# x2 a round later, last batches in two pairs, padding on three queues, fewer fillers

**Profile.** The page is one execution under the profiler, slowest core; times in us unless marked ns, Lnnn a source line. Parts: engine busy times, 40 slices in busy tenths (PEclk is TensorE's granted clock), DMA queues, the critical chain, the costliest instruction groups (busy, mean ns, idle before and its releaser), DMA issues.

```text
span 197.2 us, 6595 instructions
## 1 busy us (share of the span) xinstructions
PE 157.3 (80%) x2525; PEld 123.7 (63%) x2525; DVE 108.0 (55%) x277; ACT 79.4 (40%) x188; POOL 83.6 (42%) x149
## 2 busy tenths in 40 slices
PE   7576948798888888988878897856659898999950
PEld 2253615677676676767766776533339898988940
DVE  1666443767678796679687643564012443543530
ACT  0434567455445554454445544220023343444410
POOL 8737037000000750678025666143010755766770
PEclk9969987999999999999999999978886999999995
DMA  4856553579900000110003001105595748757310
GB/s 147 289 216 201 168 188 108 175 232 382 312 9 3 3 3 3 59 59 3 0 5 113 3 3 58 55 27 207 196 295 183 244 172 263 256 189 251 118 39 13
DMA packets 18031, 25.89 MB, mean 131 GB/s; under 512 B 2366, under 2 KB 11456, under 8 KB 18000
## 3 DMA queue, kind: packets, MB, share of 16 engines
q1 hardware_dynamic: 16016, 21.71, 32.9%
q0 software_dynamic: 1408, 3.22, 4.7%
q10 hardware_dynamic: 576, 0.54, 0.8%
HBM read 10.23 MB, written 4.69 MB: 76 GB/s over the span
## 4 chain that ended last, share of the span: by engine, by line
PE 64%; DVE 14%; issue 8%; ACT 4%; POOL 4%; DMA 3%; SPq 1%; POOLq 0%; DVEq 0%; ACTq 0%
PE bankU L1020 17%; PE bankC L1147 8%; DVE rden L701 6%; PE bankA L880 5%; PE bankU L1161 4%; PE bankX L1161 4%; PE bankX L1043 3%; PE bankA L941 3%; PE bankX L1050 3%; POOL out L470 3%; DVE attnT L708 2%; PE bankC L919 2%; DMA x_sb<-in_x 2%; PE bankX L1046 2%; PE bankX L1045 2%
## 5 line engine op out<-in xcount | busy, mean ns | idle before, releaser
L693 DVE TENSOR_REDUCE mcol<-bankA 128x8 f16<-128x1024 f32 x32 | 39.0, 1219 | 12.6 <-PE bankA L941 12.6
L1020 PE MATMUL bankU<-prob,v_sb 128*32 128x128 f32 x512 | 26.5, 279 | 10.4 <-DVE attnT L708 10.4
L558 ACT ACTIVATE prob<-bankC 128x1024 f32<-128x1024 f32 x32 | 32.7, 1022 | 3.9 <-PE bankC L951 2.6
L441 POOL DMA_INDIRECT sorted_rows<-token_row,slot x16 | 16.1, 1007 | 29.1 <-DVE slot L773 19.6
L851 DVE TENSOR_SCALAR qk_st<-bankC,qk_st 128x128 f32<-128x128 f32 x40 | 12.2, 346 | 26.3 <-PE bankC L1147 26.3
L1020 PE MATMUL bankU<-prob,one_sb 128*32 128x128 f32 x512 | 25.7, 273 | 0.0
L470 POOL DMA_INDIRECT out<-qk_st x20 | 19.8, 991 | 6.1 <-issue 6.1
L1147 PE MATMUL bankC<-qk_st 128*128 128x128 f32 x160 | 22.2, 283 | 0.2 <-ACT qk_st L615 0.2
L1020 PEld LDWEIGHTS bankU<-prob,v_sb 128*32 128x32 f32 x512 | 12.7, 109 | 13.2 <-DVE attnT L708 12.7
L1147 PEld LDWEIGHTS bankC<-qk_st 128*128 128x128 f32 x160 | 20.2, 199 | 0.6 <-ACT qk_st L615 0.6
L701 DVE RECIPROCAL rden<-bankU 128x128 f32<-128x128 f32 x16 | 15.3, 958 | 8.5 <-PE bankU L1020 8.4
(11 more groups left out here) (129 smaller groups left out, 303.1 us busy)
## 6 DMA issues: line engine op xcount, KB each, us to landing
qk_st<-experts SPq DMA_DIRECT2D x20, 322.0 KB, 3.1
qk_st<-sorted_rows SPq DMA_DIRECT2D x20, 132.0 KB, 2.6
experts<-in_wexp SPq DMA_DIRECT2D x8, 258.0 KB, 4.8
qk_st<-k_part SPq DMA_DIRECT2D x16, 128.0 KB, 2.1
qk_st<-q_part SPq DMA_DIRECT2D x16, 128.0 KB, 2.1
experts<-in_wexp SPq DMA_DIRECT2D x8, 256.0 KB, 4.8
x_sb<-in_x SPq DMA_DIRECT2D x4, 256.0 KB, 6.1
ctx_sb<-in_ctxT SPq DMA_DIRECT2D x4, 256.0 KB, 6.3
```

Source lines behind the costliest of these rows:

```text
L441: pool.indirect_dma_start(sorted_dram, bass.IndirectOffsetOnAxis(ap=slot[:, b:b + 1], axis=0), token_row[:, b, :], None, bounds_check=NROW ...
L558: act.activation(prob[:, b % 2, s], bankC[:, s], ACT.Exp, scale=SCALE).then_inc(exp_done, 1)
L693: dve.tensor_reduce(mcol[:, b % 2, 2 * SLOT * n:2 * SLOT * (n + 1)].rearrange("p (i w) -> p i w", i=2)[:, :, 0:NG], bankA2[:].rearrange("p ...
L1020: ins = pe.matmul(bankU[SLOT * g:SLOT * g + SLOT, at:at + T], v_sb[:, b, g, i, :] if weights is None else weights, prob[:, b % 2, s], star ...
```

**Old kernel.**

| | before |
|---|---|
| time, median of 3 runs (us) | 197.32 (197.28 to 198.41) |
| the profiled execution's own time (us) | 198.97 |
| span of the profiled execution (us) | 197.2 |
| TensorE matmul busy | 157.3 us, 80% of the span |
| VectorE busy | 108.0 us, 55% |
| ScalarE busy | 79.4 us, 40% |
| GpSimd busy | 83.6 us, 42% |
| granted TensorE clock, 100 to 116 us / 132 to 144 us / 160 to 180 us | 1.00 / 0.78 / 1.00 |

**Reference program.**

```python
x = x + tanh(g_xattn[0]) * attention(layernorm(x), ctx, ctx)   # 16 heads, softmax over 128 keys
def ffn(x):                                                    # on layernorm(x)
    logits = xf @ gate_w.T + gate_b
    top1 = argmax(logits, axis=-1)
    for e in range(8):
        h = relu(xf @ w1[e].T + b1[e])                         # 128 -> 512
        y = h @ w2[e].T + b2[e]                                # 512 -> 128
        out = out + where((top1 == e)[:, None], y, 0)
x = x + tanh(g_ffn[0]) * ffn(layernorm(x))
```

**Patch.** x2 of batch i-4 is made at the head of round i, ahead of the scores, where x2 of batch i-3 was made behind the first `times_v`; the transpose of the row maxima goes behind `times_v`, and ScalarE's evictions are ordered to match. The last four batches form groups of two and two (three and one before). Of the eight paddings SyncE issues four, ScalarE two and GpSimd two, where SyncE and ScalarE issued four each; GpSimd's stand ahead of its last scatters. SyncE reads the rows of two blocks before its first loads, then of three, then of five at a time, where it read five each time. Of the filler matmuls ahead of the blocks 18 and 6 stay of 20 and 16.

```diff
@@ -55,7 +55,7 @@
 
 
 
-GROUPS = [(0, 4), (4, 8), (8, 12), (12, 15), (15, 16)]
+GROUPS = [(0, 4), (4, 8), (8, 12), (12, 14), (14, 16)]
 LOOP_GROUPS = 3
 SEED_ROUND, CHOOSE_ROUND, RANK_ROUND, PLACE_ROUND = 7, 8, 9, 10
 
@@ -74,7 +74,7 @@
 V_BO, V_GB, V_GAIN = 0, D, D + NE
 NVEC = V_GAIN + 2
 
-BUSY_AT_START, BUSY_BEFORE_ROWS, BUSY_BEFORE_BLOCKS = 14, 20, 16
+BUSY_AT_START, BUSY_BEFORE_ROWS, BUSY_BEFORE_BLOCKS = 14, 18, 6
 
 
 def program(nc, x, ctxT, vecs, wexp, b2r, constf, consth, out):
@@ -223,7 +223,7 @@
             sem(n) for n in ("std2_done", "rst2", "nmr2_done", "xn2_pool", "xn2_act", "xn2_dve"))
         route, onehot_done, rank_mm, slot_done, count_mm, pad_rows, block_rows = (
             sem(n) for n in ("route", "onehot_done", "rank_mm", "slot_done", "count_mm", "pad_rows", "block_rows"))
-        scattered, spare_init, padded = (sem(n) for n in ("scattered", "spare_init", "padded"))
+        scattered, spare_init, padded, padded_pool = (sem(n) for n in ("scattered", "spare_init", "padded", "padded_pool"))
         blk_in = [sem(f"blk_in{n}") for n in range(NBUF)]
         w_in = [sem(f"w_in{n}") for n in range(WBUF)]
         bT_mm, bT_ev, h_mm, h_act, h_dve, y_mm, res_done, out_done = (
@@ -264,7 +264,7 @@
 
             return engine.If(first_rows(kind, SURE, 1)[0] < SPARE)
 
-        def pad_regions(queue, engine, e0, e1):
+        def pad_regions(queue, engine, e0, e1, padded):
 
             queue.wait_ge(pad_rows, 1)
             queue.wait_ge(fill_done, 1)
@@ -315,7 +315,7 @@
             sp.wait_ge(fill_done, 1)
             sp.dma_start(sorted_dram[SPARE:SPARE + 128, :], fill[:]).then_inc(spare_init, 16)
 
-            pad_regions(sp, mybir.EngineType.SP, 0, NE // 2)
+            pad_regions(sp, mybir.EngineType.SP, 0, 4, padded)
 
 
             sp.wait_ge(ld_exp, 32 * NE)
@@ -338,7 +338,7 @@
                 sp.dma_start(wblk[:, k % WBUF, :], experts[:, bass.ds(row // REGION, 1), 0:WCOPY]).then_inc(w_in[k % WBUF], 16)
 
 
-            AT_ONCE, AHEAD = SURE // 4, 1
+            STARTS, AHEAD = [0, 2, 5, 10, 15, SURE], 1
 
             def load_blocks(k0, k1):
                 rows = dict(zip(range(k0, k1), first_rows(mybir.EngineType.SP, k0, k1 - k0)))
@@ -346,15 +346,16 @@
                     for k in range(AHEAD):
                         load_weights(k, rows[k])
                     sp.wait_ge(spare_init, 16)
-                    sp.wait_ge(padded, 16 * NE)
+                    sp.wait_ge(padded, 16 * 6)
+                    sp.wait_ge(padded_pool, 16 * 2)
                     sp.wait_ge(scattered, 16 * NB)
                 for k in range(k0, k1):
                     load_block(k, rows[k])
                     if k >= AHEAD:
                         load_weights(k, rows[k])
 
-            for k0 in range(0, SURE, AT_ONCE):
-                load_blocks(k0, k0 + AT_ONCE)
+            for k0, k1 in zip(STARTS, STARTS[1:]):
+                load_blocks(k0, k1)
             with more_blocks(sp, mybir.EngineType.SP):
                 load_blocks(SURE, NBLK)
 
@@ -437,7 +438,7 @@
                     elif k == LOOP_GROUPS:
                         pool.wait_ge(xn2_act, b - GROUPS[k][0] + 1)
                     else:
-                        pool.wait_ge(xn2_dve, 1)
+                        pool.wait_ge(xn2_dve, b - GROUPS[k][0] + 1)
                     pool.indirect_dma_start(sorted_dram, bass.IndirectOffsetOnAxis(ap=slot[:, b:b + 1], axis=0),
                                             token_row[:, b, :], None, bounds_check=NROWS - 1,
                                             oob_is_err=False).then_inc(scattered, 16)
@@ -453,6 +454,7 @@
                     pool.tensor_scalar(experts[:, :, W_B2:WCOPY], experts[:, :, W_B2:WCOPY],
                                        tg[:, 1:2], 0.0, ALU.mult, ALU.add).then_inc(b2g_done, 1)
             scatter(LOOP_GROUPS)
+            pad_regions(pool, mybir.EngineType.Pool, 6, NE, padded_pool)
             scatter(LOOP_GROUPS + 1)
 
             def residual_b2(k):
@@ -575,38 +577,41 @@
                 act.activation(raw[:, b, :], bankX[:, 384:384 + NE], ACT.Copy).then_inc(raw_ev, 1)
 
             for i in range(1, NB + 1):
-                ev_mT(i - 1)
+                if i >= 4:
+                    ev_x2(i - 4)
                 if i == 1:
+                    ev_mT(0)
                     k_hi_part(3)
                     ev_xnT(3)
                 if i >= 2:
                     exps(i - 2, 1)
-                if i >= 3:
-                    ev_x2(i - 3)
+                    ev_mT(i - 1)
+                if i >= 4:
+                    ev_raw(i - 4)
                 exps(i - 1, 0)
                 if i == 1:
                     v_hi_part(3)
                     q_hi_part(3)
-                if i >= 3:
-                    ev_raw(i - 3)
             exps(NB - 1, 1)
-            ev_x2(NB - 2)
-            ev_raw(NB - 2)
+            ev_x2(NB - 3)
+            ev_raw(NB - 3)
 
             def std_x2(k):
                 act.wait_ge(agg2, GROUPS[k][1])
                 act.activation(std2[:, cols(k)], mv2[:, cols(k), 1], ACT.Sqrt, bias=eps_col[:]).then_inc(std2_done, 1)
 
             std_x2(LOOP_GROUPS)
-            ev_x2(NB - 1)
-            ev_raw(NB - 1)
-            std_x2(LOOP_GROUPS + 1)
+            ev_x2(NB - 2)
+            ev_raw(NB - 2)
             act.wait_ge(nmr2_done, 1)
             for b in bats(LOOP_GROUPS):
                 act.activation(token_row[:, b, 0:D], token_row[:, b, D:2 * D], ACT.Identity,
                                bias=nmr2[:, b:b + 1], scale=rstd2[:, b:b + 1]).then_inc(xn2_act, 1)
-
-            pad_regions(act, mybir.EngineType.Activation, NE // 2, NE)
+            ev_x2(NB - 1)
+            ev_raw(NB - 1)
+            std_x2(LOOP_GROUPS + 1)
+
+            pad_regions(act, mybir.EngineType.Activation, 4, 6, padded)
 
             def ev_bT(k):
                 act.wait_ge(bT_mm, k + 1)
@@ -810,17 +815,18 @@
             choose(2)
             finish_attention(NB - 2, 2)
             x2_stats(NB - 3)
-            x2_stats(NB - 2)
-            finish_attention(NB - 1)
             own_logits(3)
             choose(3)
             own_norm2(3)
+            finish_attention(NB - 1)
             place(3)
+            x2_stats(NB - 2)
             x2_stats(NB - 1)
             own_logits(4)
             choose(4)
-            dve.tensor_scalar(token_row[:, NB - 1, 0:D], token_row[:, NB - 1, D:2 * D], mv2[:, NB - 1, 0:1], rstd2[:, NB - 1:NB],
-                              ALU.subtract, ALU.mult).then_inc(xn2_dve, 1)
+            for b in bats(4):
+                dve.tensor_scalar(token_row[:, b, 0:D], token_row[:, b, D:2 * D], mv2[:, b, 0:1], rstd2[:, b:b + 1],
+                                  ALU.subtract, ALU.mult).then_inc(xn2_dve, 1)
             dve.wait_ge(count_mm, 1)
             dve.wait_ge(rank_mm, 5)
             dve.tensor_tensor(steer[:, NBLK:NBLK + NE], bankU[:, 0:NE], cf[:, C_REG:C_REG + NE], ALU.add).then_inc(pad_rows, 1)
@@ -1027,7 +1033,7 @@
                 pe.wait_ge(ld_half, 16)
                 pe.wait_ge(gbias_done, 2)
                 if b >= 3:
-                    pe.wait_ge(raw_ev, b - 2)
+                    pe.wait_ge(x2T_ev, b - 2)
                 pe.transpose(bankX[:, 0:T // 2].bitcast(F16), mcol[:, b % 2, :], ident_h).then_inc(mT_mm, 1)
 
 
@@ -1047,6 +1053,7 @@
 
             def gate(b):
                 pe.wait_ge(x2T_ev, b + 1)
+                pe.wait_ge(mT_ev, min(NB, b + 4))
                 pe.matmul(bankX[:, 384:384 + NE], x2T[:, b % 2, :], gate_c[:], start=True, stop=True).then_inc(raw_mm, 1)
 
 
@@ -1087,38 +1094,40 @@
             project_v(3)
             project_q(3)
             for i in range(2, NB):
+                if i >= 4:
+                    residual(i - 4)
                 scores_and_shifted(i, 0, i - 2)
+                times_v(i - 2, 0)
                 max_T(i - 1)
-                times_v(i - 2, 0)
-                if i >= 3:
-                    residual(i - 3)
                 if i >= RANK_ROUND and (i - RANK_ROUND) % CB == 0:
                     rank((i - RANK_ROUND) // CB, False)
                 scores_and_shifted(i, 1, i - 1)
-                if i >= 3:
-                    gate(i - 3)
+                if i >= 4:
+                    gate(i - 4)
                 times_v(i - 2, 1)
 
+            residual(NB - 4)
             shifted(NB - 2, 1)
             max_T(NB - 1)
             times_v(NB - 2, 0)
-            residual(NB - 3)
             shifted(NB - 1, 0)
+            gate(NB - 4)
             rank(2, False)
-            gate(NB - 3)
             times_v(NB - 2, 1)
             shifted(NB - 1, 1)
-            keep_busy(3, bankA[1], ident_h, ch[:, 0:384])
+            residual(NB - 3)
+            keep_busy(2, bankA[1], ident_h, ch[:, 0:384])
+            gate(NB - 3)
             times_v(NB - 1, 0)
+            times_v(NB - 1, 1)
             residual(NB - 2)
+            keep_busy(2, bankA[1], ident_h, ch[:, 0:384])
             gate(NB - 2)
```

(8 more changed lines are left out.)

**After the run.** The edit saved 2.6% of the run time.

| | before | after |
|---|---|---|
| time, median of 10 runs (us) | 197.81 (196.19 to 203.73) | 195.66 (191.31 to 200.19) |
| ratio to before, 95% interval | | 0.9735 (0.965 to 0.982) |
| span of the profiled execution (us) | 197.2 | 193.8 |

0.0265 of 197.3 us are 5.2 us, and 3.6 to 6.9 us by the interval; the medians of all ten runs lie only 2.15 us apart.

The account below looks back on a forecast made before the run. The prediction saw TensorE and VectorE's attention chain taking turns in the loop, with waits behind it and before the first block. From 197.3 us it took 3 (loop), 1 (pairs) and 0.5 (start): 192.8 us, range 189.8 to 196.4.

Parts of the forecast that it names:

- terms for the loop: In the loop, x2's four matmuls at the round's head fill TensorE's wait for attnT: 0.25 us net over twelve rounds, 3 us.
- for the pairs: Behind the loop, groups of two take the choice of batches 12 and 13 ahead of the last attention: 1 us gained.
- the one for the start: Before the first block, two rows first and ten fewer fillers, less GpSimd's paddings and a lower clock: 0.5 us gained.
- The price forecast for it: In each round, the late transposed maxima's eviction stands open before the next scores: 0.28 us, some 0.5 with hand-overs.
- the choice of batches 12 and 13: Behind the loop, it moves ahead of the last attention, with the square root's table load there too; 1 us gained is net.
- the 2 us that two rows and fewer fillers were to give: Before the first block, SyncE's two rows first and ten fewer fillers would give 2 us, cut to 0.5 by paddings and clock.
- The way to the other side: Scatters land 3 us later, exposed eviction eats the loop's gain, first blocks run longer at low clock: 200 us; over 1% slower 0.08.

**Why the prediction was right, and where its terms were off.**

The forecast of 192.8 us, 4.5 us less than before, was right in direction, and the ratio to before gives 5.2 us (3.6 to 6.9). The median of ten runs, 195.66 us, lies in the range of 189.8 to 196.4, near its upper end, and only 2.15 us below that of before. That the sum came so near is in part luck: its terms for the loop and for the pairs were too small, and the one for the start was too large. The times of the parts do not split the gain either (the loop's part alone 2.9% faster, the pairs alone 2.5%, the whole change 2.65%), so the shares below are read from the traces.

**The main cause is the loop, and it is the one that was named.** TensorE waited 9.8 us in 14 rounds for VectorE's normalised attention; after the change it waits 0.5 us, because the four matmuls of x2 of an earlier batch run meanwhile. With the loop's part alone the ratio was 0.9715 (0.957 to 0.986). From the seventh to the fourteenth reciprocal of the softmax sums, seven rounds, the four kernels with the loop's part took 36.48 to 36.50 us and three with the loop of before 39.48 to 39.49. With x2 only made a batch later, at its old place, the wait stayed at 0.77 us a round, so the slack of a batch is not what takes it away. That leaves the place at the head, where the trace shows x2's matmuls beside the reciprocal; moving x2 without the transposed maxima, or these without x2, was not tried. The price forecast for it is there too: the eviction of the transposed maxima, now late, leaves TensorE idle for 0.41 us in a round, where some 0.5 us was forecast.

**Its size, 0.25 us a round and 3 us in all, was too small.** A plain round fell from 5.51 to 5.19 us, by 0.32. Two kinds of round gained more. Where VectorE places a group between reciprocal and normalising, attnT comes later still, and x2 now covers that as well: 5.85 to 5.37 us. And the first of the rounds that were counted, 5.51 us, fell to 4.71, since no x2 falls into it any more. From the first to the fourteenth reciprocal the changed kernel gained 3.74 us (72.54 to 68.80), and 4.89 us (to 67.65) in the run that had the start of the blocks as before; a pause of TensorE of 1.0 us in an early round, which no other engine ended, makes up most of the difference between the two.

**The pairs behind the loop, forecast at 1 us, are worth twice that.** The reason was right: the statistics of the last batch no longer stand behind a long wait for a rank (0.77 us where it was 1.95). From the last reciprocal to the last one-hot it takes 5.78 us (121.67 to 127.45) where it took 7.67 (122.99 to 130.66). What was overcharged is the choice of batches 12 and 13, which with the square root's table load (1.28 us) now stands ahead of the last reciprocal, from 118.44 to 121.67: the last reciprocal came no later for it, 11.38 us behind the fourteenth (110.29 to 121.67) where it was 11.63 (111.36 to 122.99), since the last products with v now stand ahead of x2 of batch 14 and the choice runs beside them. The whole stretch fell by 2.14 us, and by 2.87 us with the pairs alone. The Trainium skill, "ScalarE: Activation LUTs", section "What ACT_TABLE_LOAD costs", gives about 1283 ns for the load and about 1380 ns for a drain with it; the trace agrees with the load, and the activation behind it started 1.30 us after the load began (118.44 to 119.74), with the one ahead of it ended 0.01 us before, so the measured price here is the load alone.

**The start of the blocks, forecast at 0.5 us, shows no gain.** From the last one-hot choice of experts to the end the traces show 66.54 us before and 66.35 after, and 66.30 with the old start in the changed kernel. Over all kernels, the three with the new paddings and reads took 66.35 to 68.60 us there and the five with the old ones 64.26 to 66.54. Of the 2 us that two rows and fewer fillers were to give, the reads gave 0.7 us: the first weights were issued 8.89 us behind the last one-hot where it was 9.60. About 0.4 us of that went to the paddings of GpSimd, behind which the last scatter was issued 2.6 us later (6.28 us behind the last one-hot where it was 3.66, and 4.24 with the loop's part and the pairs but the old paddings) and held up the first load of a block. In the end the first transpose comes 0.91 us earlier, and the blocks then take 0.72 us longer, their first 5 us at a granted clock of 0.50 where it was 0.84. With the start's part alone the two were 1.23 us and 3.29 us.

The way to the other side that the prediction named (late scatters, the exposed eviction, a low clock) is there in all three parts. The last scatter came nearly the 3 us later that were named, but only 0.4 us of it reached the first load; the eviction gives back 0.4 us of the 0.7 us won in a plain round; and with the low clock the blocks took 0.7 us longer in the changed kernel and 3.3 us longer with the start's part alone.

**What to carry to other kernels.**

When two engines hand a tile back and forth, look for work of an earlier iteration that is ready when the wait begins, and price what has to move behind it: here 0.7 us of wait a round became 0.4 us of another. Size such a term by kind of round, since the rounds with extra work on the other engine gain most. Count fillers twice, once for the time by which they hold up the first real work and once for the clock that this work finds; here the two nearly cancelled in the changed kernel (0.91 us won, 0.72 us lost), and with the start's part alone the clock cost more than the time won (3.29 us to 1.23).

**What the runs showed of the hardware that was not expected.**

TensorE paused for 1.04 to 1.05 us in the middle of the product with v of an early round, between two matmuls that wait for no other engine. In the changed kernel:

```profile
55.67 0.39 PE L1026 MATMUL bankU<-prob,one_sb 128*32 128x128 f32 x4
57.10 0.30 PE L1026 MATMUL bankU<-prob,one_sb 128*32 128x128 f32 x2 [1.04 <-issue]
```

In the changed kernel with 20 and 16 fillers, and in the kernel before with the loop's part alone, it stands at the same place of the program, behind the same four matmuls. With the pairs alone there is one of 0.48 us elsewhere in the same stretch; in the kernel with the loop and the pairs no pause is listed, but the same round took 5.46 us where most plain rounds took 5.19; before has none. It falls where the load of the experts' weights ends: in the 3-us slices ahead of it the DMA engines were 0.93 to 1.06 busy, and 0.08 to 0.13 in the slice that holds most of it. The kernels without the pause show the same fall, so it does not explain the pause. Once a lower clock followed it (0.67 and 0.76 in the next 6 us, with the loop's part alone), and the three early rounds together then took about 3 us more. In each of the three traces a packet of 16 KiB of the DMA queue that the profile calls "instruction" (q8) ended 0.4 to 0.5 us ahead of the pause (in the changed kernel it took from 54.45 to 55.67). A late arrival of instructions would fit that, but it is not shown: what the pause waits for is open, and no run was made for it.

In the six kernels with 20 and 16 fillers the granted clock in the first 5 us of the blocks was 0.84, 0.99, 1.00, 0.84, 1.00 and 1.00; in the two with 18 and 6 it was 0.50 and 0.52. The blocks took 54.02 and 56.59 us at 0.50 and 0.52, 53.2 to 53.3 us at 0.84, and 51.3 to 53.1 us at 0.99 to 1.00. TensorE had stood idle for 5.25 us ahead of the last six fillers in the changed kernel.
